# The two waits of each large closing of an RK4 step, in the other order

### Which function is being tuned?

```python
def _derivative(q, p, drive, coupling, bias):
    i_couple = jnp.tanh(q) @ coupling.T
    dq = q - q ** 3 / 3.0 - p + drive + i_couple + bias
    dp = EPSILON * (q + ALPHA - BETA * p)
    return (dq, dp)

def _rk4_step(q, p, drive, coupling, bias):
    dq1, dp1 = _derivative(q, p, drive, coupling, bias)
    dq2, dp2 = _derivative(q + 0.5 * DT * dq1, p + 0.5 * DT * dp1, drive, coupling, bias)
    dq3, dp3 = _derivative(q + 0.5 * DT * dq2, p + 0.5 * DT * dp2, drive, coupling, bias)
    dq4, dp4 = _derivative(q + DT * dq3, p + DT * dp3, drive, coupling, bias)
    q_next = q + DT / 6.0 * (dq1 + 2 * dq2 + 2 * dq3 + dq4)
    p_next = p + DT / 6.0 * (dp1 + 2 * dp2 + 2 * dp3 + dp4)
    return (clip(q_next, -CLAMP, CLAMP), clip(p_next, -CLAMP, CLAMP))

# lax.scan of _rk4_step over time; the output is x + q_trace
```

### What does the change do?

In `close_large` the two waits are written in the other order. As compiled, TensorE's wait (`coupled[h]`) is now carried by the VectorE instruction itself, and the wait on VectorE's own `pre_ready` stands ahead of it in an instruction of its own; in the kernel before it was the other way round. Both halves, all four stages and all 256 steps are affected, 2048 closings. Nothing else is changed.

```diff
             def close_large(n, k, h):
+                dve.wait_ge(coupled[h], n + 1)
                 dve.wait_ge(pre_ready, n + 1)
-                dve.wait_ge(coupled[h], n + 1)
                 dve.scalar_tensor_tensor(half(rough, h), g_ps[h][:, :, 0, :], G_TIMES[k], half(pre, h),
                                          ALU.mult, ALU.add).then_inc(rough_ready[h], 1)
```

### Where does the old version spend its time?

How to read it: one execution, slowest core, us unless ns; L and a number is a source line. 1 busy time by engine, 2 the same in 40 slices (tenths; PEclk the granted TensorE clock), 3 DMA queues, 4 the chain that set the end, 5 groups by cost and what they waited for, 6 DMA issues and landing times.

```text
span 1805.3 us, 96829 instructions
## 1 busy us (share of the span) xinstructions
PE 1159.4 (64%) x33045; PEld 1015.4 (56%) x33045; DVE 1508.6 (84%) x11686; ACT 1170.0 (65%) x7809; POOL 1088.3 (60%) x3589
## 2 busy tenths in 40 slices
PE   4666666666666666666666666666666666666665
PEld 3555555555555555555555555555555555555554
DVE  7888888888888888888888888888888888888887
ACT  3666666666666666666666666666666666666665
POOL 3656665656666666666666666665656666656664
DMA  1000000000000000000000000000000000000000
GB/s 43 3 15 15 15 15 3 15 15 15 15 8 10 15 15 15 15 3 15 15 15 15 4 15 15 15 15 15 3 15 15 15 15 4 15 15 15 9 9 9
DMA packets 9765, 24.05 MB, mean 13 GB/s; under 512 B 548, under 2 KB 552, under 8 KB 9272
## 3 DMA queue, kind: packets, MB, share of 16 engines
q1 hardware_dynamic: 9272, 17.86, 3.8%
HBM read 9.47 MB, written 8.39 MB: 10 GB/s over the span
## 4 chain that ended last, share of the span: by engine, by line
DVE 55%; ACT 32%; issue 11%; DVEq 1%; PE 0%; DMA 0%; POOL 0%; POOLq 0%
ACT t_hilo L279 14%; DVE t_hilo L439 11%; DVE pre L454 9%; DVE rough L463 8%; ACT tf_ps L282 5%; DVE q_all L434 5%; DVE tf_ps L448 4%; DVE v L458 4%; DVE q_raw L473 3%; ACT q_ps L286 3%; DVE x L458 3%; ACT q_r L274 3%; DVE base L458 2%; DVE tf_ps L446 2%; DVE t_lo_top L439 1%
## 5 line engine op out<-in xcount | busy, mean ns | idle before, releaser
L219 PE MATMUL g_ps<-t_hilo,w_lo 128*128 128x16 f16 x16384 | 590.8, 174 | 621.0 <-ACT t_hilo L279 371.4
L219 PEld LDWEIGHTS g_ps<-t_hilo,w_lo 128*128 128x128 f16 x16384 | 523.2, 104 | 749.4 <-ACT t_hilo L279 743.6
L224 PE MATMUL g_ps<-t_hilo,w_hi 128*128 128x32 f16 x16384 | 611.4, 188 | 1.2 <-DVE t_lo_top L439 0.5
L279 ACT ACTIVATE t_hilo<-rough 128x32 f16<-128x32 f32 x2048 | 393.7, 225 | 319.6 <-DVE rough L463 298.4
L224 PEld LDWEIGHTS g_ps<-t_hilo,w_hi 128*128 128x128 f16 x16384 | 519.5, 104 | 15.6 <-DVE t_lo_top L439 1.1
L439 DVE CUSTOM_DVE_ANT_1 t_hilo<-tf_ps,t_hilo 128x32 f16<-128x32 f32 x2048 | 309.3, 187 | 122.5 <-ACT tf_ps L282 53.0
L463 DVE SCALAR_TENSOR_TENSOR rough<-g_ps,pre 128x32 f32<-128x32 f32 x2048 | 337.3, 187 | 49.6 <-issue 4.7
L338 POOL TENSOR_TENSOR b_r<-b,q_r 128x64 f32<-128x64 f32 x256 | 81.4, 318 | 362.7 <-ACT q_r L274 362.7
L454 DVE SCALAR_TENSOR_TENSOR pre<-tf_ps,base 128x64 f32<-128x64 f32 x1024 | 227.5, 222 | 46.8 <-DVE base L458 0.9
L473 DVE SCALAR_TENSOR_TENSOR q_ps<-g_ps,rough 128x32 f32<-128x32 f32 x1536 | 236.6, 197 | 15.7 <-issue 6.1
L282 ACT ACTIVATE tf_ps<-q_ps 128x32 f32<-128x32 f32 x1536 | 211.0, 181 | 9.3 <-DVE q_ps L473 5.6
(11 more groups left out here) (74 smaller groups left out, 1911.0 us busy)
## 6 DMA issues: line engine op xcount, KB each, us to landing
x_nat<-in_x SPq DMA_DIRECT2D x32, 256.0 KB
out<-y_nat SPq DMA_DIRECT2D x32, 256.0 KB
c_nat<-in_L_cond_coupling SPq DMA_DIRECT2D x1, 1024.0 KB, 5.8
cond_nat<-in_cond SPq DMA_DIRECT2D x1, 32.0 KB, 5.5
bias_nat<-in_L_cond_bias SPq DMA_DIRECT2D x1, 2.0 KB
```

The lines of the kernel that those rows point to most:

```text
L219: return pe.matmul(g_ps[j // HJ][:, j % HJ, 1, :], w_lo[:, k, j * P:(j + 1) * P], t_hilo[n % 2][:, k, 0, :], start=(j % HJ == 0 and k == 0 ...
L224: return pe.matmul(g_ps[j // HJ][:, j % HJ, :, :], w_hi[:, k, j * P:(j + 1) * P], t_hilo[n % 2][:, k, :, :], start=False, stop=(k == J - 1 ...
L279: act.activation(t_hi(n, h), half(rough, h), ACT.Tanh, scale=one_over_s).then_inc(th_ready[h], 1)
```

### How long did it take before?

| | before |
|---|---|
| time, median of 3 | 1806.86 us |
| profiled execution, its own time | 1807.33 us |
| its span | 1805.3 us |
| busy: DVE / ACT / PE / POOL | 84% / 65% / 64% / 60% |
| chain that ended last, by engine | DVE 55%, ACT 32%, issue 11%, DVEq 1% |
| chain, lines pre L454 and rough L463 | 9% and 8% of the span |
| rough L463 | 2048 instructions, 337.3 us busy, 187 ns each |
| large matmuls g_ps L224 | 16384 instructions, 611.4 us busy |

### What was expected?

The prediction took the kernel as one serial chain from stage to stage, through VectorE where the change acts. Terms of +31 us (stages 0 and 3) and -9 us (stage 1) gave about +22 us: 1829 us, range 1814 to 1840 us.

### Faster or slower?

New time over old: 1.0104, so slower.

| | before | after |
|---|---|---|
| time, median | 1807.18 us (4 executions) | 1825.66 us (4 executions, 1823.79 to 1826.46) |
| ratio to before | | 1.0104, 95% interval 1.0092 to 1.0116 |
| profiled execution, its own time | 1807.33 us | 1826.46 us |
| its span | 1805.3 us | 1824.4 us |

The kernel became slower by 18.5 us, or 0.072 us in each of its 256 steps. No line's own work grew by as much, as the page of the kernel after shows: busy shares of the engines, the chain that ended last by engine, and the group of the large closings.

The account below looks back on a forecast made before the run.

Parts of the forecast that it names:

- in stages 0 and 3 pre's signal is the last to come: First closings of stages 0 and 3: pre's wait standing ahead costs 2 x 0.07 = +0.14 us a step, +31 us.
- two places of the kernel before: Stage 3: pre starts 0.10 us after base, wait ahead; rough 0.04 us after pre, wait carried (0.03 in stage 0).
- one step in eight: Steps with an output tile's work between pre and the closing hide the difference; some 225 steps pay.
- The gain in stage 1: Second closing about 0.05 us sooner after TensorE's matmuls, first perhaps 0.01 us later: -0.04 us a step, -9 us.
- Stage 2 counts for nothing: Stage 2's closings have slack behind another chain, from v to a ScalarE product, so nothing was counted there.
- The case for a faster kernel, 1788 us: TensorE's halves release stage 2's chain, stage 1's closings gain 0.07 us each, stages 0 and 3 pay 0.03: about 1788 us.

### Why was the prediction right, and which term was mis-sized?

The change swaps which of the large closing's two waits is carried by the VectorE instruction itself (now TensorE's) and which stands ahead of it in an instruction of its own (now that for VectorE's own `pre`). 1829 us was forecast, in a range of 1814 to 1840; the kernel takes 1825.66 us against 1807.18, a ratio of 1.0104 (1.0092 to 1.0116).

**Main cause: in stages 0 and 3 pre's signal is the last to come, and its wait now stands ahead.** The prediction priced this from two places of the kernel before: an own result whose wait stands ahead starts its reader 0.10 us later, one whose wait is carried by the reader 0.03 to 0.04 us later. That held: in nearly all steps without an output tile's work the gap from pre's end to the closing was 34 to 36 ns before and 104 to 106 ns after. With the swap in stages 0 and 3 alone the kernel took 1838.01 us (+31.7; forecast for this part +31). The chain shows where the 70 ns go: the gap is now 0.03 us to the wait instruction, 0.02 us in it and 0.04 us from there to the closing, where it was 0.03 us in all. Before, the queue passed its separate wait, on TensorE's signal, while pre still ran. The Trainium skill ("Perfetto Trace Analysis", section "DVE / Act Engine Instruction (TENSOR_ADD, Activation, etc)") describes the mechanism: once an instruction has been pushed into the engine's wait queue, the sequencer is free for the next one, so a wait carried by the instruction is waited out behind decoding. By that rule, the trace agrees: 0.02 us of "issue" in front of rough before, 0.09 us with the wait instruction after.

**The prediction let one step in eight pay nothing, and that held.** In 31 of the 256 steps an output tile's instruction stands between pre and the closing; there the mean gap in stage 0 is 181.2 ns before and 180.3 after, and in stage 3 175.1 and 175.1.

**The gain in stage 1 had the right sign and was too small.** This is the term that missed. The prediction took 0.05 us for the second closing's earlier start, subtracted 0.01 us for the first closing's later one, and got -0.04 us a step, -9 us. Measured with the swap in stage 1 alone: 1792.72 us, -13.6 us, or 0.053 us a step. The second closing starts 57 ns after TensorE's last large matmul instead of 117, 60 ns sooner. Next to nothing is to be subtracted for the first closing, though it does start 24 ns later: from pre's end in stage 1 to the next pre's end it takes 1552 ns with both closings of stage 1 swapped, 1551 with the second closings alone, 1609 with the first closings alone and 1608 before. The whole kernels agree: with the swap in the first closings of all stages it took 1839.72 us (+33.4), only 1.7 us more than with both closings of stages 0 and 3, and with the swap in the second closings of all stages 1791.34 us (-14.9).

**Stage 2 counts for nothing, as forecast.** Its first closing starts 31 ns later and its second 54 ns sooner after pre's end (303.3 to 248.9 ns), but what follows them waits for ScalarE's q_r, a product of q that ScalarE makes once VectorE's v is done. With the swap in stage 2 alone the ratio was 0.9993 (0.9983 to 1.0002).

The sum: +31 - 9 = +22 us forecast, +31.7 - 13.6 = +18.1 us by the separate runs (each known to about 3 us), +18.5 us measured for the whole. The difference to the forecast lies in stage 1.

**The case for a faster kernel, 1788 us, did not come about.** It needed TensorE to release the chain in stage 2 too, both closings of stage 1 to gain, and stages 0 and 3 to pay only 0.03 us because the queue hides the separate wait. In stage 1 only the second closing gained. The queue hid the separate wait in the kernel before because TensorE's signal came before pre had ended; a wait for pre's own result can be passed only after pre's end, and nothing ran in that time.

### What carries over to other kernels?

Where an instruction needs two signals, the one that comes last belongs on the instruction itself and the one that comes early ahead of it; the wrong way round costs 0.07 us here each time. Decide this for each place by the gap between the later signal and the start, and not once for a helper: the first closing wants pre's wait on the instruction in stages 0 and 3, and the second closing of stage 1 wants TensorE's. Swapping the second closings alone, in all stages, took the kernel from 1806.28 to 1791.34 us. A local gap counts only where the chain goes through it: 31 and 54 ns moved in stage 2 and gave nothing.

Another place of the same kind is left in stage 2. The first small closing carries the wait for its rough, and the wait for ScalarE's q_r, which comes last, stands ahead of it: the closing starts 103 ns after q_r's end, in the median, before the change and after it. By the same rule that wait belongs on the instruction. No run tries it.

### What did the runs show of the hardware beyond what was expected?

- A separate wait instruction takes 21 ns in the trace, all 2048 of them, and with the way from it to the engine's start it adds about 70 ns to the gap behind a late signal (34 to 104 ns in the median). In the kernel after:

```profile
L462 DVEq EVENT_SEMAPHORE  x2048: 21/21/21, 27.8 to 1816.7; - x187
```

- The place of the wait counts for TensorE's signal too: from the end of the last large matmul to the second closing of stage 1 it took 117 ns with the wait ahead and 57 with the wait on the instruction. The ends of matmuls are modelled, so it is the difference, 60 ns, that can be trusted.
- Two waits ahead of one instruction were compiled into a single wait instruction, and it took 50 ns instead of 21, although the second signal had come long before: 29 ns more in front of the closing, and 11.7 us for the kernel. 512 closings had it, and an output tile's work hides it in 62 of them.
- The Trainium skill ("VectorE: DVE Perf Modes", section "The DRAIN you can't avoid") reports a series of copies in which a semaphore after each cost nothing. That compares a semaphore with none. Here both kernels have the same waits, on instructions of about 0.2 us, and their place alone is worth 70 ns behind a late signal; so for where a wait stands the measurement decides.
